# A graph network's last stage sums its gathered rows as high and low parts with zero-one selections instead of fp32 products with weighted selections

### What does this kernel compute?

```python
# h: 100000 x 256 (layer input to the second convolution), x1: 100000 x 128
msgs     = h[src]                                        # rows gathered by edge
summed   = segment_sum(msgs, dst, num_segments=100000)
deg      = segment_sum(ones(len(src)), dst, num_segments=100000)
h_neigh  = where(deg[:, None] > 0, summed / maximum(deg, 1.0)[:, None], 0.0)
out      = x1 + (h @ W_self2 + h_neigh @ W_neigh2 + b2)  # 256 -> 128
```

### What does the change do?

In the last stage ScalarE multiplies each gathered row by its weight and rounds it to fp32r (`rhi`), VectorE computes the product again and subtracts (`rlo`), and the selection `ones_at` holds only zeros and ones, in fp32r. TensorE sums both parts: 12 matmuls with fp32r operands instead of 6 with fp32 operands. ScalarE splits group k+1 between `thi` and `nhi` of group k; VectorE computes the low part of k+1 between the selections of k+2 and `nlo` of k. TensorE waits for `rlo` where it waited for the gathered rows. `add_split_windows` is a helper that `phase2` has used already.

```diff
-        def add_split_windows(win, ps, b, hi_q, lo_q, pick_q, col):
+        def add_split_windows(win, ps, b, hi_q, lo_q, pick_q, col, fresh):
...
                 for part in (hi_q, lo_q):
                     done = nc.tensor.matmul(bank[:, :, win.step * w:win.step * w + win.span], part[P, w, col:col + 128],
                                             window_of(win, pick_q, w).rearrange("p (j c) -> p j c", c=win.span),
-                                            start=False, stop=(w == win.n - 1 and part is lo_q), skip_group_check=True)
+                                            start=(fresh and w == 0 and part is hi_q), stop=(w == win.n - 1 and part is lo_q), skip_group_check=True)
...
+                rhi = [st(f"{tag}rhi{q}", [128, win.n, HID], F32R) for q in range(RING)]
+                rlo = [st(f"{tag}rlo{q}", [128, win.n, HID], F32R) for q in range(RING)]
+                ones_at = [st(f"{tag}ones_at{q}", [128, PICKW], F32R) for q in range(RING)]
...
-                    def prepare(k, q, r):
+                    def place(k, q, r):
                         V.tensor_copy(locs[q][P, 0:win.n], loc_all[P, bass.ds(k * win.n, win.n)])
-                        V.tensor_copy(wgts[q][P, 0:win.n], wgt_all[P, bass.ds(k * win.n, win.n)]).then_inc(s_locs, 1)
+                        V.tensor_copy(wgts[r][P, 0:win.n], wgt_all[P, bass.ds(k * win.n, win.n)]).then_inc(s_locs, 1)
+
+                    def picks(k, q, r):
                         dve.wait_ge(s_locs, k + 1)
                         for j in range(win.n):
-                            last = V.tensor_scalar(window_of(win, pick[r], j), iota_cols[P, 0:PLACES * win.span], locs[q][P, j:j + 1],
-                                                   wgts[q][P, j:j + 1], ALU.is_equal, ALU.mult)
+                            last = V.tensor_scalar(window_of(win, ones_at[r], j), iota_cols[P, 0:PLACES * win.span],
+                                                   locs[q][P, j:j + 1], None, ALU.is_equal)
                         last.then_inc(s_prep, 1)
+
+                    def low(k, r):
+                        dve.wait_ge(s_rhi, k + 1)
+                        for j in range(win.n):
+                            last = V.scalar_tensor_tensor(out=rlo[r][P, j, :], in0=rows[r][P, j, :], scalar=wgts[r][P, j:j + 1],
+                                                          in1=rhi[r][P, j, :].bitcast(F32), op0=ALU.mult, op1=ALU.subtract)
+                        last.then_inc(s_rlo, 1)
...
-                            prepare(k + 2, q, (n + 2) % RING)
+                            place(k + 2, q, (n + 2) % RING)
+                            picks(k + 2, q, (n + 2) % RING)
+                        if n + 1 < G:
+                            low(k + 1, (n + 1) % RING)
                         if n < G:
                             dve.wait_ge(s_nhi, k + 1)
...
+                    def high(k, r):
+                        act.wait_ge(r_in[r], used4(k, r, 16 * win.n))
+                        act.wait_ge(s_locs, k + 1)
+                        for j in range(win.n):
+                            last = A(rhi[r][P, j, :], rows[r][P, j, :], ACT.Copy, scale=wgts[r][P, j:j + 1])
+                        last.then_inc(s_rhi, 1)
...
                             A(by_block(thi[q]), by_bank(psO), ACT.Copy).then_inc(s_thi, 1)
+                            if n + 1 < G:
+                                high(k + 1, (n + 1) % RING)
                             act.wait_ge(s_N, k + 1)
                             A(by_block(nhi[q]), by_bank(psN), ACT.Copy).then_inc(s_nhi, 1)
...
-                            pe.wait_ge(r_in[r], used4(k, r, 16 * win.n))
+                            pe.wait_ge(s_rlo, k + 1)
                             pe.wait_ge(s_prep, k + 1)
                             wait(pe, s_nlo, k)
                             for b in range(2):
-                                done = add_windows(win, psN, b, rows[r], pick[r], 128 * b, True)
+                                done = add_split_windows(win, psN, b, rhi[r], rlo[r], ones_at[r], 128 * b, True)
```

More of the change, by code:

```diff
@@ L902, in step @@
                                     pe.wait_ge(s_rlo, k + 1)
-                                done = add_split_windows(win, psT[q], b, rhi[r], rlo[r], ones_at[r], 128 * b)
+                                done = add_split_windows(win, psT[q], b, rhi[r], rlo[r], ones_at[r], 128 * b, False)
                             done.then_inc(s_T, 1)
@@ L1079, in phase4 @@
                 nhi, nlo = ahi, alo
+                rhi = [st(f"{tag}rhi{q}", [128, win.n, HID], F32R) for q in range(RING)]
+                rlo = [st(f"{tag}rlo{q}", [128, win.n, HID], F32R) for q in range(RING)]
+                ones_at = [st(f"{tag}ones_at{q}", [128, PICKW], F32R) for q in range(RING)]
                 indices = [st(f"{tag}indices{q}", [128, PLACES], I32) for q in range(IR)]
                 locs = [st(f"{tag}locs{q}", [128, PLACES]) for q in range(2)]
-                wgts = [st(f"{tag}wgts{q}", [128, PLACES]) for q in range(2)]
+                wgts = [st(f"{tag}wgts{q}", [128, PLACES]) for q in range(RING)]
+                s_rhi, s_rlo = ss(f"{phase}rhi"), ss(f"{phase}rlo")
                 h_in = [ss(f"{phase}h_in{q}") for q in range(RING)]
@@ L1180, in _ @@
                     for q in range(2):
-                        prepare(q, q, q)
+                        place(q, q, q)
+                        picks(q, q, q)
+                    low(0, 0)
                     steps(dve, step, IR)
@@ L1199, in step @@
                             A(by_block(thi[q]), by_bank(psO), ACT.Copy).then_inc(s_thi, 1)
+                            if n + 1 < G:
+                                high(k + 1, (n + 1) % RING)
                             act.wait_ge(s_N, k + 1)
                             A(by_block(nhi[q]), by_bank(psN), ACT.Copy).then_inc(s_nhi, 1)
+                    high(0, 0)
                     steps(act, step)
```

### Where does the old version spend its time?

How to read it: one execution, slowest core, us unless ns; L and a number is a source line. 1 busy time by engine, 2 the same in 40 slices (tenths; PEclk the granted TensorE clock), 3 DMA queues, 4 the chain that set the end, 5 groups by cost and what they waited for, 6 DMA issues and landing times. The chain is left out here.

```text
span 4957.5 us, 114691 instructions
## 1 busy us (share of the span) xinstructions
PE 4694.1 (95%) x32062; PEld 4336.4 (87%) x32062; DVE 4141.3 (84%) x13725; ACT 3051.2 (62%) x4815; POOL 3272.1 (66%) x2849
## 2 busy tenths in 40 slices
PE   0899999999899999999999899999989999999996
PEld 0799999999888888888888899999988888888886
DVE  6899999999789999999998788888876666666664
ACT  0799999999767777777776344444434444444443
POOL 3777777777566666666664788888866666666663
PEclk9999999999999999999999899999999999999998
DMA  0455555555477777777775667666668888888884
GB/s 22 125 151 153 151 149 150 153 152 149 135 183 193 191 192 191 191 193 192 193 190 155 167 191 191 191 191 192 190 172 212 215 217 216 216 215 217 217 216 126
DMA packets 561573, 880.23 MB, mean 178 GB/s; under 512 B 265432, under 2 KB 274836, under 8 KB 561494
## 3 DMA queue, kind: packets, MB, share of 16 engines
q1 hardware_dynamic: 309902, 720.94, 51.2%
q0 software_dynamic: 250752, 158.40, 15.1%
q10 hardware_dynamic: 840, 0.01, 0.0%
HBM read 644.92 MB, written 308.00 MB: 192 GB/s over the span
## 5 line engine op out<-in xcount | busy, mean ns | idle before, releaser
L463 POOL DMA_INDIRECT rows<-h_rows,p4e_indices x600 | 766.4, 1277 | 442.6 <-DVE p4e_indices L1141 272.8
L463 POOL DMA_INDIRECT rows<-in_x_dram,idx_ring x600 | 826.2, 1377 | 324.1 <-POOL idx_ring L459 169.1
L463 POOL DMA_INDIRECT rows<-h_rows,idx_ring x600 | 799.7, 1333 | 324.6 <-POOL idx_ring L459 168.5
L463 POOL DMA_INDIRECT rows<-x_rows,p3e_indices x600 | 766.4, 1277 | 231.6 <-issue 162.1
L434 PE MATMUL bank<-pick,rows 125*128 125x168 f32 x4800 | 789.7, 308 | 9.2 <-DMA rows<-h_rows,p4e_indices 8.1
L411 ACT ACTIVATE act_f<-bank,b_col 128x500 f32<-128x500 f32 x800 | 537.4, 672 | 293.8 <-PE bank L395 293.8
L434 PEld LDWEIGHTS bank<-pick,rows 125*128 125x128 f32 x4800 | 698.7, 191 | 9.8 <-DMA rows<-h_rows,p4e_indices 8.5
L1156 DVE TENSOR_TENSOR tlo<-bank,thi 128x1000 fp32r<-128x1000 f32 x200 | 240.0, 1200 | 379.2 <-ACT thi L1199 379.1
L411 ACT ACTIVATE ahi<-bank,b_col 128x500 fp32r<-128x500 f32 x800 | 540.6, 676 | 0.0
L393 PE MATMUL bank<-tlo,w_hi 128*128 128x500 f32 x1200 | 507.1, 423 | 1.3 <-ACT ahi L411 1.3
L1042 ACT ACTIVATE p3e_h<-bank 125x1024 f32<-125x1024 f32 x200 | 204.9, 1025 | 475.1 <-PE bank L395 465.6
(11 more groups left out here) (216 smaller groups left out, 14737.4 us busy)
## 6 DMA issues: line engine op xcount, KB each, us to landing
h_rows<-p1e_h SPq DMA_DIRECT2D x200, 448.0 KB
p2e_h<-h_rows SPq DMA_DIRECT2D x200, 448.0 KB
h_rows<-p3e_h SPq DMA_DIRECT2D x200, 448.0 KB
p4e_h<-h_rows SPq DMA_DIRECT2D x200, 448.0 KB
x_rows<-p2e_x SPq DMA_DIRECT2D x200, 227.5 KB
p3e_x<-x_rows SPq DMA_DIRECT2D x200, 227.5 KB
p4e_x<-x_rows SPq DMA_DIRECT2D x200, 227.5 KB
p1e_x<-in_x_dram SPq DMA_DIRECT2D x200, 224.0 KB
```

Of the source, the lines that this page charges most:

```text
L463: nc.gpsimd.indirect_dma_start(out=rows[q][P, w, 0:width], out_offset=None, in_=table, in_offset=bass.IndirectOffsetOnAxis(ap=ring[q_idx][ ...
```

### How long did it take before?

| What | Value |
|---|---|
| Median of 3 runs | 4957.06 us |
| The profiled execution: time / span | 4959.22 / 4957.5 us |
| TensorE busy (share of the span) | 4694.1 us (95%) |
| VectorE / ScalarE / GpSimd busy | 84% / 62% / 66% |
| Last stage, 3750 to 4900 us: TensorE busy | 1147.07 of 1150 us, granted clock 1.00 |
| The same stretch: VectorE / ScalarE / GpSimd busy | 778.50 / 518.28 / 735.76 us |
| The same stretch: DMA share, rate | 0.82, 215 GB/s |
| The same stretch: executions of `tlo` (one per group) | 193, so 5.96 us for a group |

### What was expected?

TensorE was taken to bound the last stage before, a two-group loop after; keeping about 0.17 of 0.28 us per group, 34 us in all, gave 4923 us. Predicted: 4920 us, 8 times in 10 between 4898 and 4950 us.

### Did it help?

Faster: a run takes 0.76% less time than it did.

The changed kernel takes 4918.97 us (median of 4 runs, 4917.71 to 4919.94) where the kernel before takes 4956.26 us (median of 4 runs, 4954.85 to 4958.76). The ratio is 0.9924, 95% interval 0.9907 to 0.9941: 37.3 us, or 0.75%, less.

What follows compares the result with a forecast made beforehand.

Steps and rivals of the forecast that it cites:

- TensorE bounds the last stage before: Last stage, kernel before: TensorE is the bound, busy 1147 of 1150 us, with 5.96 us for a group.
- the sums get 0.28 us shorter: Last stage, TensorE's sums: 1.60 us becomes 1.32 us, so 5.68 us a group by TensorE alone, 56 us over 200 groups.
- a loop over two groups takes over: Last stage: the next sums wait for `nlo`; 5.17 + 1.08 + 5.18 + 0.15 us, 11.58 us for two groups, 5.79 us each.
- the change adds 1.1 us to VectorE's order ahead of `nlo`: Last stage, VectorE: three 256-wide operations ahead of `nlo`, from 0.41 us for a like subtraction with some overlap, 1.1 us in all.
- 0.17 us of the gain per group is kept, 34 us in all: Last stage: about 0.17 of the 0.28 us per group stays, 34 us in all, giving 4923 us.
- transfers stay out of the way: Last stage, DMA: busy share goes from 0.82 to about 0.85, and the gathers still land well ahead.
- The way to a slower kernel: VectorE's multiply-subtract costs 0.6 us, not 0.41, apiece: loop about 12.3 us, kernel about 4995 us; slower given 0.09.

### Why the prediction held, and where its terms were off

The main cause of the result: TensorE's own pace for a group fell from 5.96 to 5.60 us, worth 71 us over the stage, and 30 us of that were given back, because the VectorE operations that make the low parts of the gathered rows stand ahead of the low part of the sums (`nlo`), which the next group's sums wait for. Two measurements show it. With the same operations moved behind `nlo` the kernel took 4888.62 us, and with the parts made for only four groups it took 4888.49 us, against 4918.97 us. One more VectorE operation of 0.40 us per group gave 4957.26 us ahead of `nlo` and 4917.73 us behind it.

"The loop" below is the chain from the sums of one group over the next group's transposes, `tlo` and `nlo` to the sums two groups on; it is open where TensorE no longer waits for `nlo`.

- **That TensorE bounds the last stage before** held: 5.96 us for a group, and `nlo` ended 1.3 us ahead of the sums that need it.
- **That the sums get 0.28 us shorter, so that TensorE alone would take 5.68 us**, was the mis-sized term. The sums themselves fell from 1.60 to 1.38 or 1.39 us, 0.21 us instead of 0.28, as the first of the twelve matmuls starts 0.15 us ahead of the second (4302.93 to 4303.08) and only the others about 0.11 us apart. But the time around them fell too, which the forecast put at nothing. Over 53 to 57 groups of the timelines, with the low parts made behind `nlo`, the weights' product behind the sums takes 2.76 instead of 2.85 us up to the next transposes, and the output transposes take 0.46 instead of 0.54 us up to the sums. With only the sums put back to fp32 products in the changed kernel the weights' product takes 2.84 us again, and the step into the sums at least 0.53 us: the fp32 products cost their neighbours 0.08 us on either side. Together TensorE alone needs 5.60 us, 0.36 us less, not 0.28. The kernel as changed is held by the loop, so this term didn't decide its time.
- **That a loop over two groups takes over** held, and its terms were close. Forecast were 5.17 + 1.08 + 5.18 + 0.15 = 11.58 us; the trace has 5.18 us from the start of the sums to the end of the next transposes (4302.93 to 4308.11), 1.08 us to `tlo`, 5.09 us to the end of `nlo` (4309.19 to 4314.28) and 0.14 us to the sums: 11.49 us, 5.745 us for a group. Over 56 groups it is 5.74 us.
- **That the change adds 1.1 us to VectorE's order ahead of `nlo`** came out as 1.0 us, by two misses that nearly cancel: the three operations take 1.19 us, at 0.40 us each, and the selections, whose price the forecast left as it was, fell from 0.85 to 0.66 us, spacing to the next operation, with one comparison and no product.
- **That 0.17 us of the gain per group is kept, 34 us in all**, was slightly small: 0.21 us, 41 us in the stage. The sum gave 4923 us, and the forecast leaned to 4920 us in case the operations were cheaper. They weren't; the selections were. A start of the stage that is 3.0 us longer and an end that is 1.3 us longer, which it hadn't counted, took part of the difference back. The loop was foreseen, but that 4920 us lies within 1.1 us of 4918.97 us is in part luck.
- **That transfers stay out of the way** held: in the kernel that is 30 us faster still they run at 227 GB/s, against 224.
- **The way to a slower kernel**, 0.6 us for each multiply-subtract, didn't come: 0.40 us apiece in VectorE's order. The danger was real all the same: one more operation of 0.40 us ahead of `nlo` took the whole gain, 4957.26 us.

The profile's busy share hid the loop. TensorE reads as busy 1095.15 of 1100 us in the changed kernel and 1094.77 with the loop open, though a group takes 5.75 us in the one and 5.60 in the other; the list of waits has 1.6 us for a wait that costs 30. The ends of the pipelined matmuls are modelled and reach over the gap: the four output transposes show 0.70 us each time, whether the sums start 0.46 us after their start, as with the loop open, or 0.61 us, the average of the changed kernel. The Trainium skill's page "Perfetto Trace Analysis", section "Identifying the Most-Contended Engine", says that the share of time in matmuls is a poor measure of how near TensorE is to its limit. The trace agrees: one busy share goes with two different paces, and here the share is too high, as it covers a wait of 0.15 us in each group.

The Trainium skill's page "FP8 and Floating Point Precision", section "TensorE Precision Notes", has a true fp32 product as four passes through the array. No run here counts passes: the trace has two records for an fp32 product, at 1.60 / 6 = 0.27 us for the product against 1.38 / 12 = 0.115 us for an fp32r matmul of the same 168 columns, a factor of 2.3.

### What carries over to other kernels?

When work moves from the bounding engine to another one, ask not only whether it fits there, but what stands behind it in that engine's order: once the loop is longer than the bounding engine's own time, each microsecond ahead of the operation that frees a single PSUM buffer costs half a microsecond per group here, and behind that operation the 0.40 and the 1.19 us that were tried cost nothing. Add up the loop (product, evacuation, the other engine's order, release) and compare it with the bounding engine's own time for as many groups, two here. And measure TensorE by the distance between starts of the same operation, not by its busy share.

### What did the runs show of the hardware?

- Fp32 products cost beyond their own span: the first fp32r matmul behind them is followed by the next one 0.34 us later in the kernel before (4304.23 to 4304.57) and 0.26 us later in the changed kernel (4304.31 to 4304.57), and the step from the output transposes into them is 0.08 us longer (0.54 against 0.46 us).
- On VectorE, a selection of 168 columns with a comparison alone took 306 ns, with comparison and product 364 ns; its output is fp32r in the one and fp32 in the other, and no run separates these two differences. In the second stage the same comparison alone took 368 ns, so what sets it isn't settled.
- Where TensorE had waited for `nlo`, six fp32 products took 1.67 us up to the next matmul, and 1.60 us where it hadn't. Twelve fp32r matmuls took 1.38 and 1.39 us. What makes the fp32 products longer was not tried.
- Two limits that were reckoned within 0.02 us of each other gave a pace worse than both in the kernel with the split made and the sums in fp32: 6.02 us, where TensorE alone takes 5.96 us and the loop was reckoned at 5.97 us. The longer sums behind a wait account for 0.036 us of it.
